# First attention: the softmax sums taken from a column of ones in the values, and the outputs divided instead of the weights

**Profiler page.** How to read it: one execution, slowest core, us unless ns; L and a number is a source line. 1 busy time by engine, 2 the same in 40 slices (tenths; PEclk the granted TensorE clock), 3 DMA queues, 4 the chain that set the end, 5 groups by cost and what they waited for, 6 DMA issues and landing times. The chain is left out here.

```text
span 1129.8 us, 22311 instructions
## 1 busy us (share of the span) xinstructions
PE 891.1 (79%) x7790; PEld 743.3 (66%) x7790; DVE 677.7 (60%) x1672; ACT 509.6 (45%) x1111; POOL 391.5 (35%) x379
## 2 busy tenths in 40 slices
PE   0695089999996452999963999999999999956766
PEld 0353067777775442788843998999989999953334
DVE  3417668888883750221113667777777777646867
ACT  0123346666662361111113555565655656437654
POOL 2006634545441583900005535354453524200000
PEclk9978589999996555999985899999999999986769
DMA  9400000000000713554400000000000000000002
GB/s 184 122 7 0 1 2 2 1 0 0 0 0 2 239 45 101 179 181 148 143 21 16 16 1 12 1 10 6 2 8 0 6 0 0 2 1 1 1 11 70
DMA packets 33077, 43.55 MB, mean 39 GB/s; under 512 B 8944, under 2 KB 27394, under 8 KB 33028
## 3 DMA queue, kind: packets, MB, share of 16 engines
q1 hardware_dynamic: 23536, 33.67, 10.1%
q0 software_dynamic: 8256, 8.34, 2.8%
q10 hardware_dynamic: 1236, 0.91, 0.4%
HBM read 34.21 MB, written 9.04 MB: 38 GB/s over the span
## 5 line engine op out<-in xcount | busy, mean ns | idle before, releaser
L1440 ACT ACTIVATE ta_o_hi<-ps 128x276 fp32r<-128x276 f32 x256 | 98.9, 403 | 146.7 <-PE ps L1366 146.7
L1383 PE MATMUL ps<-ta_o_hi,tied_w_hi 128*128 128x276 f32 x512 | 159.5, 311 | 0.0
L1587 DVE TENSOR_TENSOR ta_o_lo<-ps,ta_o_hi 128x276 fp32r<-128x276 f32 x256 | 105.3, 445 | 88.0 <-ACT ta_o_hi L1440 87.0
L1384 PE MATMUL ps<-ta_o_lo,tied_w_hi 128*128 128x276 f32 x512 | 148.6, 290 | 0.0
L1385 PE MATMUL ps<-ta_o_hi,tied_w_lo 128*128 128x276 f32 x512 | 148.5, 290 | 0.0
L1713 POOL TENSOR_TENSOR ta_e<-ta_e,ta_rc 69x552 f32<-69x552 f32 x64 | 70.9, 1108 | 163.4 <-DVE ta_rc L1573 163.2
L1383 PEld LDWEIGHTS ps<-ta_o_hi,tied_w_hi 128*128 128x128 f32 x512 | 97.2, 190 | 5.7 <-issue 3.9
L717 POOL TENSOR_TENSOR at_e<-at_e,at_rc 69x552 f32<-69x552 f32 x64 | 69.5, 1106 | 80.8 <-DVE at_rc L675 80.8
L1384 PEld LDWEIGHTS ps<-ta_o_lo,tied_w_hi 128*128 128x128 f32 x512 | 97.3, 190 | 0.0
L1385 PEld LDWEIGHTS ps<-ta_o_hi,tied_w_lo 128*128 128x128 f32 x512 | 96.8, 189 | 0.0
L1364 PE MATMUL ps<-ta_at_hi,ta_xhi 69*128 69x276 f32 x256 | 79.0, 308 | 5.5 <-DVE H L1593 3.8
(11 more groups left out here) (257 smaller groups left out, 2122.9 us busy)
## 6 DMA issues: line engine op xcount, KB each, us to landing
w<-in_L_ffn_W SPq DMA_DIRECT2D x16, 1024.0 KB, 8.0
ex_tied_w<-in_L_attn_weight POOLq DMA_DIRECT2D x4, 1024.0 KB, 9.6
img_hi<-in_x SPq DMA_DIRECT2D x4, 576.0 KB, 11.5
expert_rows<-zero SPq DMA_DIRECT2D x4, 552.0 KB
ex_x<-expert_rows SPq DMA_DIRECT2D x8, 276.0 KB
expert_outputs<-ex_y SPq DMA_DIRECT2D x8, 276.0 KB
img_lo<-in_x SPq DMA_DIRECT2D x2, 576.0 KB, 18.2
out<-H SPq DMA_DIRECT2D x8, 144.0 KB
```

What stands on the lines that cost most here:

```text
L1383: pe.matmul(o, w_hi, o_hi, start=(g == 0 and t == 0), stop=False)
L1384: pe.matmul(o, w_hi, o_lo, start=False, stop=False)
L1440: return act.activation(dst, src, ACT.Copy)
L1587: dve.tensor_tensor(ol[g % 2][:, :, c, o:o + NT], vb[:, j, 0:CW].rearrange("p (h t) -> p h t", h=4), oh[g % 2][:, :, c, o:o + NT], ALU.sub ...
```

**Old kernel.**

| what | value |
|---|---|
| time, median of 3 runs | 1132.26 us (1130.33 to 1134.56) |
| the profiled execution | 1131.56 us, span 1129.8 us |
| busy over the span | TensorE 891.1, VectorE 677.7, ScalarE 509.6, GpSimd 391.5 us |
| stretch 160 to 324 us, inside the first attention | TensorE 154.85, VectorE 142.01, ScalarE 110.23, GpSimd 78.29 of 164 us; granted clock 1.00 |
| GpSimd, weights times inverses (L717) | 64 instructions, 69.5 us |
| VectorE, sums (L672) and their inverses (L675) | 64 each, 44.7 us and 12.7 us |

**Computes.**

```python
def _L0_attn_ref(x, w_qkv, w_proj, b_proj):
    B, N, C = x.shape
    qkv = jnp.einsum('bnc,cd->bnd', x, w_qkv)
    qkv = qkv.reshape(B, N, 3, HEADS, HEAD_DIM).transpose(2, 0, 3, 1, 4)
    q, k, v = (qkv[0], qkv[1], qkv[2])
    attn = jnp.einsum('bhqd,bhkd->bhqk', q, k) * SCALE
    attn = jax.nn.softmax(attn, axis=-1)
    out = jnp.einsum('bhqk,bhkd->bhqd', attn, v)
    out = out.transpose(0, 2, 1, 3).reshape(B, N, C)
    return jnp.einsum('bnc,cd->bnd', out, w_proj) + b_proj

h = h + _L0_attn_ref(_layernorm(h, axis=-1), L0_attn_w_qkv, L0_attn_w_proj, L0_attn_b_proj)
```

**Change tried.** The padded values get a column of ones behind each head's 16 columns. The exponentials go unnormalised to TensorE; the product with the values then holds each head's sum in row 16 of its 32 rows. ScalarE copies the 128 x 276 result to SBUF (`ow`), two products with a constant 0/1 matrix (`pick`) spread each sum over its head's 32 rows in the same PSUM columns, VectorE inverts the 128 x 276 (`ri`) and multiplies `ow` by it into `oT`. VectorE's reductions and small reciprocals and GpSimd's multiplications go. The next unit's transposes into the shared banks wait for the inversion, and VectorE's `divided(i, q, 0)` stands ahead of `ln_shift(i + 1, q)`.

```diff
--- before.py
+++ after.py
@@ -308,6 +308,7 @@
     k.s_at_w = k.sem("s_at_w")
     k.s_at_z = k.sem("s_at_pads_zeroed")
     k.AT_LOADS = 2 * 3 + NH + 1
+    k.pick = sb("at_pick_sums", [128, 128])
 
 
 def attention_zeros(pool, k):
@@ -315,6 +316,14 @@
     pool.memset(k.wo[:], 0.0).then_inc(k.s_at_z, 1)
     for q in range(2):
         pool.memset(k.vp[q][:], 0.0).then_inc(k.s_at_z, 1)
+    for q in range(2):
+        pool.wait_ge(k.s_at_z, 2 + q)
+        pool.memset(k.vp[q][:, :, :, HD:HD + 1], 1.0).then_inc(k.s_at_z, 1)
+    pool.memset(k.pick[:], 0.0).then_inc(k.s_at_z, 1)
+    pool.wait_ge(k.s_at_z, 6)
+    for r in range(4):
+        pool.affine_select(out=k.pick[:, HP * r:HP * r + HP], in_=k.pick[:, HP * r:HP * r + HP], compare_op=ALU.not_equal,
+                           fill=1.0, base=-(HP * r + HD), pattern=[[0, HP]], channel_multiplier=1).then_inc(k.s_at_z, 1)
 
 
 def attention_loads(sp, k, ins):
@@ -353,9 +362,10 @@
         par = sb("at_parity", [128, 2])
         eb = four("at_e", [NT, HALF])
         mx = four("at_mx", [NT, 8])
-        sm = four("at_sum", [NT, 8])
-        rc = four("at_rc", [NT, 8])
         ets = two("at_et", [NT, HALF])
+        ow = two("at_o_unscaled", [128, CH, W2T])
+        ri = two("at_sums_inverse", [128, 2, W2T])
+        s_ri = sem("s_at_sums_inverse")
         oT = two("at_oT", [128, CH, W2T])
         pT = two("at_pT", [128, 2, W2T])
         s_par = sem("s_at_parity")
@@ -364,9 +374,9 @@
         s_full = [sem(f"s_at_bank_full{i}") for i in range(2)]
         s_drained = [sem(f"s_at_bank_drained{i}") for i in range(2)]
         s_kd = sem("s_at_kd")
-        s_S, s_mx, s_sub, s_exp, s_sum, s_rc, s_nrm = (
-            sem(f"s_at_{n}") for n in ("scores", "max", "sub", "exp", "sum", "recip", "norm"))
-        s_T, s_te, s_PV, s_xa = (sem(f"s_at_{n}") for n in ("turned", "turned_sb", "pv", "out_sb"))
+        s_S, s_mx, s_sub, s_exp = (sem(f"s_at_{n}") for n in ("scores", "max", "sub", "exp"))
+        s_T, s_te, s_PV, s_xa, s_sum, s_o = (
+            sem(f"s_at_{n}") for n in ("turned", "turned_sb", "pv", "out_sb", "sums", "out_divided"))
         sc = k.ps[:, 0:4, 0:2 * W2T]
         tb = k.ps[0:NT, 4:6, 0:CW]
         vb = k.ps[:, 4:6, CW:CW + W2T]
@@ -470,11 +480,11 @@
 
             def turn(i, q, j, m):
                 n = unit(i, q, 2 * j + m)
-                pe.wait_ge(s_nrm, n + 1)
+                pe.wait_ge(s_exp, n + 1)
                 if m == 1:
                     pe.wait_ge(s_te, n)
                 elif not (isinstance(n, int) and n == 0):
-                    pe.wait_ge(s_xa, sample(i, q, j))
+                    pe.wait_ge(s_ri, sample(i, q, j))
                 for h in range(8):
                     x = pe.transpose(tb[:, h // 4, NT * (h % 4):NT * (h % 4) + NT],
                                      eb[2 * j + m][:, NT * h:NT * h + NT], k.ident[0:NT, 0:NT])
@@ -490,8 +500,15 @@
                                           ets[m][:, CW * c + NT * r:CW * c + NT * r + NT], start=True, stop=True)
                 x.then_inc(s_PV, 1)
 
+            def sums(i, q, j):
+                pe.wait_ge(s_xa, sample(i, q, j) + 1)
+                for m in range(2):
+                    x = pe.matmul(vb[:, m, :].rearrange("p (c t) -> p c t", c=2), k.pick[:],
+                                  ow[q][:, 2 * m:2 * m + 2, NT * j:NT * j + NT], start=True, stop=True)
+                x.then_inc(s_sum, 1)
+
             def project(i, q, u):
-                pe.wait_ge(s_xa, sample(i, q, 2))
+                pe.wait_ge(s_o, sample(i, q, 2))
                 b = fill(u)
                 for e in range(2):
                     for c in range(CH):
@@ -521,6 +538,7 @@
                 weigh(i, q, 0)
                 if nxt:
                     scores(ni, nq, 0)
+                sums(i, q, 0)
                 if prev:
                     back(bq, use(i, q, PROJ), use(i, q, BACK))
                 turn(i, q, 1, 0)
@@ -534,11 +552,12 @@
                 if nxt:
                     drained(pe, FIRST[Q, 1] if isinstance(i, int) and (i, q) == (0, 0) else use(bi, bq, Q))
                     scores(ni, nq, 1)
+                sums(i, q, 1)
                 if two_on:
                     heads_of(q, K, use(i, q, K))
 
             pe.wait_ge(k.s_at_w, 16 * k.AT_LOADS)
-            pe.wait_ge(k.s_at_z, 3)
+            pe.wait_ge(k.s_at_z, 10)
             for q in range(2):
                 turn_tokens(0, q, FIRST[HT, q])
                 drained(pe, FIRST[HT, q])
@@ -593,7 +612,7 @@
 
             def out_heads(i, q, j):
                 act.wait_ge(s_PV, sample(i, q, j) + 1)
-                copy(oT[q][:, :, NT * j:NT * j + NT].rearrange("p (m c) t -> p m c t", m=2),
+                copy(ow[q][:, :, NT * j:NT * j + NT].rearrange("p (m c) t -> p m c t", m=2),
                      vb.rearrange("p m (c t) -> p m c t", c=2)).then_inc(s_xa, 1)
 
             def pair(i, q, prev, nxt, two_on):
@@ -664,15 +683,13 @@
                     dve.tensor_tensor(e, s, x.unsqueeze(3).broadcast_to([NT, 4, 2, NT]),
                                       ALU.subtract).then_inc(s_sub, 1)
 
-            def sums(i, q, j):
-                for m in range(2):
-                    u = 2 * j + m
-                    n = unit(i, q, u)
-                    dve.wait_ge(s_exp, n + 1)
-                    dve.tensor_reduce(sm[u][:], eb[u][:].rearrange("p (h t) -> p h t", h=8), X,
-                                      ALU.add).then_inc(s_sum, 1)
-                    dve.wait_ge(s_sum, n + 1)
-                    dve.reciprocal(rc[u][:], sm[u][:]).then_inc(s_rc, 1)
+            def divided(i, q, j):
+                dve.wait_ge(s_sum, sample(i, q, j) + 1)
+                heads = lambda t: t[q][:, :, NT * j:NT * j + NT].rearrange("p (m c) t -> p m c t", m=2)
+                dve.reciprocal(ri[j][:], vb).then_inc(s_ri, 1)
+                dve.wait_ge(s_ri, sample(i, q, j) + 1)
+                dve.tensor_tensor(heads(oT), heads(ow), ri[j][:].rearrange("p m (c t) -> p m c t", c=2),
+                                  ALU.mult).then_inc(s_o, 1)
 
             def add_proj(i, q, u):
                 b = filled(dve, u)
@@ -685,21 +702,20 @@
                 less_max(i, q, 1)
                 if two_on:
                     ln_stats(i + 1, q)
-                sums(i, q, 1)
+                divided(i, q, 0)
                 if two_on:
                     ln_shift(i + 1, q)
                 if prev:
                     add_proj(bi, bq, use(i, q, BACK))
                 if nxt:
                     less_max(ni, nq, 0)
-                    sums(ni, nq, 0)
+                divided(i, q, 1)
 
             dve.tensor_reduce(par[:], k.mask[:].rearrange("p (h e) -> p e h", e=2), X, ALU.add).then_inc(s_par, 1)
             for q in range(2):
                 ln_stats(0, q)
                 ln_shift(0, q)
             less_max(0, 0, 0)
-            sums(0, 0, 0)
             all_pairs(dve, pair)
             add_proj(LAST // 2, 1, use(PAIRS // 2, 0, BACK))
 
@@ -709,14 +725,6 @@
                 pool.wait_ge(s_ve, i * 2 + (q + 1))
                 pool.tensor_tensor(rs[q][:], rs[q][:], k.mhalf[0:NT, 0:2], ALU.pow).then_inc(s_rs, 1)
 
-            def norm(i, q, j):
-                for m in range(2):
-                    u = 2 * j + m
-                    pool.wait_ge(s_rc, unit(i, q, u) + 1)
-                    e = eb[u][:].rearrange("p (h t) -> p h t", h=8)
-                    pool.tensor_tensor(e, e, rc[u][:].unsqueeze(2).broadcast_to([NT, 8, NT]),
-                                       ALU.mult).then_inc(s_nrm, 1)
-
             def by_parity(q, u):
                 drained(pool, u)
                 pool.tensor_tensor(kd[q][:], kT[q][:].unsqueeze(2).broadcast_to([128, 2, 2, W2T]),
@@ -726,9 +734,6 @@
             def pair(i, q, prev, nxt, two_on):
                 if two_on:
                     ln_rstd(i + 1, q)
-                norm(i, q, 1)
-                if nxt:
-                    norm(*after(i, q), 0)
                 if two_on:
                     by_parity(q, use(i, q, K))
 
@@ -737,7 +742,6 @@
             pool.wait_ge(s_par, 1)
             for q in range(2):
                 by_parity(q, FIRST[K, q])
-            norm(0, 0, 0)
             all_pairs(pool, pair)
 
     clear(nc, used)
```

**After the run.** Run time went up by 10.5%.

The changed kernel takes 1249.82 us (median of 4 runs, 1249.19 to 1253.39) against 1131.3 us before; the ratio is 1.1051, with a 95% interval of 1.1016 to 1.1087. That is 118.5 us more. The profiled execution has a span of 1248.4 us, and TensorE's mean granted clock over it is 0.83 (0.879 before).

A forecast was written before the change was run, and what follows sets the result against it. TensorE was taken to bound the first attention at 12.66 us a pair; 3.8 us more a pair over 14 full pairs, two shorter ones and the tail made about 60 us, so 1192 us, with 1160 to 1228 us 8 times in 10.

The forecast's parts named there:

- TensorE sets the pace, and freeing GpSimd is worth nothing: First attention: TensorE is busy 154.85 of 164 us and hardly waits for GpSimd, so freeing GpSimd costs nothing and gains nothing.
- VectorE ends with about as much work: VectorE, per pair: 3.6 us of reductions and reciprocals go; two wide reciprocals and two multiplications near 445 ns come.
- The inversion takes about 1.6 us: VectorE's reciprocal of 276 elements a row: some 1.6 us, at about 5 ns an element, estimated from two short rows.
- Four products take 0.6 us a pair: TensorE gains four products of 138 columns, 0.6 us a pair, by the eight in 1.16 us.
- The next turn of weights and the token transposes wait for the round trip, and the one at the pair's end is covered but for 0.9 us; a pair grows by 3.8 us: Token transposes move 2.9 us later; the second round trip, behind the K product, adds about 0.9 us; a pair grows 3.8.
- With a reciprocal as quick as the multiplication it would still be about 35 us: Whole kernel: about 35 us of loss, in place of about 60, if the reciprocal were as quick as the multiplication.
- On the high side, idle TensorE could lose its full clock: TensorE, idle in the new gaps, could lose its full clock; a risk on the high side, with no size given.
- Rival, the round trips hide behind other work: Early turns no longer wait for normalisation, so time falls to about 1122 us; faster by over 0.5% was given 0.03.

**Why the prediction was wrong.**

The prediction was 1192 us with a range of 1160 to 1228 us; measured were 1249.8 us. The direction was right, the size was half: 60 us were forecast and 118.5 us came. The step that failed is the clock: idle TensorE was named as a risk and put into the sum at nothing, and it cost about 37 us.

The main cause is the inversion of 276 elements a row on VectorE, standing in a round trip from TensorE and back. It costs twice: by its length, and by the gaps on TensorE behind which its granted clock falls. With the reciprocal alone replaced by a quick operation on the same elements (a multiplication by 0.02, so that nothing is divided by the sums), the kernel took 1176.3 us, 73.5 us less. "Clock held" below means that products whose results nobody reads were put into TensorE's gaps, after which the granted clock was 1.00 from 180 to 320 us; a wait stays behind each group of them (0.28 to 0.51 us), so they lengthen nothing. In steps whose pieces were each measured (they add up to 120.5 and not to 118.5 us, since the changed kernel was measured beside 1131.3 us and the others beside 1129.1 and 1129.3 us):

| step | from, to (us) | us |
|---|---|---|
| added products alone, nothing waiting for them, no filling | 1129.3 (1129.1 beside that run), 1153.6 | 24 |
| the round trip and order of the change with a quick operation in place of the reciprocal, clock held | 1153.6, 1158.8 | 5 |
| the real reciprocal, clock held | 1158.8, 1212.5 | 54 |
| the clock let go | 1212.5, 1249.8 | 37 |

Point by point:

- *TensorE sets the pace, and freeing GpSimd is worth nothing.* The first half is right. GpSimd's busy time in the stage fell from 95 to 29 us and the stage still grew; no run frees GpSimd alone, so the second half is not shown.
- *VectorE ends with about as much work.* Near enough: 171 us before, 186 us after. Its busy time was never the bound; it idled 118.5 us waiting for the sums, while TensorE waited for one of its instructions.
- *The inversion takes about 1.6 us.* Too low: 1883 ns each. From two short instructions (163 ns for one element, 199 ns for eight) the slope came out as 5 ns an element; over the long one it is (1883 - 199) / 268 = 6.3 ns. Two in a pair make 0.6 us of error. Yet this was the reading that mattered: a multiplication of the same size takes 445 ns, and costing the reciprocal like one would have missed 54 us. The Trainium skill (VectorE: DVE Perf Modes, First, the fixed hardware budget) says that the reciprocal is an iterated division with a repeat count of 8; by the section Mode 1× (REGULAR) of the same page an addition delivers one result a cycle. The trace agrees in kind: 1883 ns for the reciprocal of 276 elements, 445 ns for their multiplication.
- *Four products take 0.6 us a pair.* Mis-sized by two. The row of eight records in 1.16 us was taken for eight products, but the program issues four there: each f32 product appears as two records. With the added products alone, on the kernel before, the time rose by 24.4 us in place of about 10.
- *The next turn of weights and the token transposes wait for the round trip, and the one at the pair's end is covered but for 0.9 us; a pair grows by 3.8 us.* The mechanism was right: the trace shows 1.63 us of idle TensorE ahead of the third turn of a pair, 0.56 to 1.00 us ahead of the token transposes and up to 1.03 us ahead of the first turn. With the clock held at 1.00 by filling the gaps, a pair took 17.47 us against 12.66, 4.8 us more, and the kernel 1212.5 us, inside the range. The missing 1.0 us are the products, the longer inversion, and a wait of the projection for the multiplication (0.31 us) that the sum did not have. The place of VectorE's shift, which feeds the token transposes, was tried apart: with it put back ahead of the division and the clock held, the kernel took 1204.1 us, 8 us less, so the shift's place is a small part.
- *With a reciprocal as quick as the multiplication it would still be about 35 us.* It was 47 us (1176.3 us), and 29.5 us with the clock held (1158.8 us). The second is near by luck: the products were put at 10 us and cost 24, while the rest of the round trips with a short operation, left at 25 us, came to 5. The inversion's own length was so put at 25 of the 60 us and measured at 54 with the clock held.
- *On the high side, idle TensorE could lose its full clock.* This is the step that failed. It was named, given no price and left out of the sum. The granted clock in the first attention fell from 0.96 to 0.75 (1.00 to 0.76 in its middle), and the eight matmul records that form a pair's queries took 2.15 us in place of 1.16. Filling the same gaps with products that nobody reads brought the clock back to 1.00 and the time to 1212.5 us, so the clock was worth the 37 us. The page of before already had slices granted 0.5 to 0.7; a sum that opens gaps in every pair should have carried a term for it. The Trainium skill (TensorE: Matmul & The Clock Gate, Part 1) puts it that the throttled state is the default and activity lifts it. The runs agree: only unread products were added, and 1.00 was granted in place of 0.76.
- *Rival, the round trips hide behind other work.* They did not. With the clock held, the copy of the outputs and a short operation did hide for the most part (5 us above the products alone, 0.67 us a pair); 1.88 us of inversion in the same place did not.

What stays open is why the clock fell further, from 0.76 to 0.71, when the gap before the token transposes was closed by the order alone (1251.9 us). That it did is measured; what the clock answered to was not isolated. Open too is how the inversion's 54 us divide between the turns that wait for the shared banks and the later projection: no run gave the sums columns of their own.

**What to carry to other kernels.**

Moving a scale from the weights to the outputs trades many cheap parallel instructions for one dependent round trip. Before counting saved work, ask what the engine that sets the pace will wait for, and cost the reciprocal by its elements in a row, not like a multiplication: eight sums a row inverted in 199 ns became 276 in 1883 ns. When a change opens gaps of a microsecond on a TensorE that was 94% busy at full clock (154.85 of 164 us), price the same work at the lower clock too; and before judging a small improvement in such a stage, hold the clock with unread products, or the clock can hide it.

**What the runs showed of the hardware.**

- VectorE's reciprocal of f32 from PSUM costs 1881 to 1883 ns for 276 elements a row, about 6.3 ns an element beyond a short one of eight (199 ns, read from SBUF). A multiplication by a constant of the same elements in its place took 0.45 us.
- The granted clock from 180 to 320 us did not go with the size of the gaps alone: 0.76 with gaps of 1.63 and up to 1.00 us, 0.71 after the second was replaced by one of 0.35 to 0.56 us, 0.84 with a quick operation in place of the inversion (largest gap 1.00 us), and 1.00 when unread products left waits of 0.56 us at most. In the run with 0.84 every pair had the same gap of 1.00 us, and yet one pair took 14.47 us, all of it at full rate, and its neighbours 16.0 and 17.4 us.
- A multiplication that reads and writes SBUF alone took 0.91 us at 273.71 us while GpSimd multiplied the keys until 274.32, and 0.45 us at 283.22 with GpSimd idle. In the kernel before, the shift of 69 x 2 took 0.45 us at 236.17 us while GpSimd multiplied weights until 237.67 (the row below), and takes 0.15 us in the changed kernel, where those multiplications are gone. The runs show only that they go together.

```profile
235.50 2.17 POOL L717 TENSOR_TENSOR at_e<-at_e,at_rc 69x552 f32<-69x552 f32 x2 [0.82 <-DVE at_rc L675]
```

- An f32 product stands in the trace as two matmul records: the two products of a sample are four records, 0.74 us. An f32 transpose stands as one: the eight of a unit's weights are eight records.
